# Third layer of a four-layer graph network: the dense node rows handled one step in two over both mean aggregations, instead of one a step in the first

### Which function is being tuned?

```python
def _mean_aggr(x, src, dst, n):
    s = segment_sum(x[src], dst, n)
    cnt = segment_sum(ones(src.shape[0]), dst, n)
    return s / maximum(cnt, 1.0)[:, None]

def _sage(x, src, dst, Wl, b, Wr):
    return _mean_aggr(x, src, dst, n) @ Wl.T + b + x @ Wr.T

h = relu(_sage(x, src, dst, W1l, b1, W1r))
out = _sage(h, src, dst, W2l, b2, W2r)
x = layernorm(x + out)          # x3, the input of the fourth layer
```

### What was edited?

Dense steps 0 to 24 are now done in `sage1` and dense steps 25 to 48 in `sage2`, in both at even steps only. `pipeline` learns stages of half rate (a stage with a first index runs at every second step), and all loops that hold one are unrolled by four. The stages' lags are as before. The dense stages' places in the lists: in `sage1` as before; in `sage2` ScalarE does the normalising between the edge's square root and its copies and the dense root last, VectorE does the dense shifts first and the dense moments last, and the dense load and store stand in the DMA queue between the loads, the dump and the store of the edge rows. Nothing else is changed.

```diff
@@ pipeline
-        for lag, stage, count in stages:
-            if 0 <= s - lag < count:
-                stage(step(s - lag))
+        for lag, stage, count, *half in stages:
+            t = s - lag
+            if half and t >= 0 and t % 2 == 0 and t // 2 < count:
+                stage(step(half[0] + t // 2))
+            elif not half and 0 <= t < count:
+                stage(step(t))
...
+def nodes_half(lag, stage, first, count):
+    return (lag, stage, count, first)
+def early_half(lag, stage):
+    return nodes_half(lag, stage, 0, EARLY_HALF)            # EARLY_HALF = 25
+def late_half(lag, stage):
+    return nodes_half(lag, stage, EARLY_HALF, DENSE_STEPS - EARLY_HALF)
...
@@ sync, sage1
-            pipeline(sp, DENSE_FULL, edges((0, load_own(L, L["tr_b"], x2_table, own_rows, L["own"])))
-                     + [nodes(0, load_nodes(D, y_nodes, 0, "n_row"))] + edges((1, dump))
-                     + [nodes(2, store_nodes(D, x3_table, SLOTS))] + edges((3, store)))
+            load_y, store_x3 = load_nodes(D, y_nodes, 0, "n_row"), store_nodes(D, x3_table, SLOTS)
+            pipeline(sp, STEPS, edges((0, load_own(L, L["tr_b"], x2_table, own_rows, L["own"])))
+                     + [early_half(0, load_y)] + edges((1, dump)) + [early_half(2, store_x3)] + edges((3, store)), per=4)
@@ sync, sage2
-            pipeline(sp, STEPS, edges((0, both), (1, dump), (4, store)))
+            pipeline(sp, LATE_LOOPED, edges((0, both)) + [late_half(0, load_y)] + edges((1, dump)) + [late_half(2, store_x3)]
+                     + edges((4, store)), per=4)
@@ scalar, sage1
-            pipeline(act, DENSE_FULL, edges((2, h1_rows), (1, sage_relu))
-                     + [nodes(1, normed_rows(D, "n", node_in, node_out, "n_row", "n_out"))]
-                     + edges((0, sage_copies)) + [nodes(0, roots(D, "n"))])
+            dense_x3, dense_root = normed_rows(D, "n", node_in, node_out, "n_row", "n_out"), roots(D, "n")
+            pipeline(act, STEPS, edges((2, h1_rows), (1, sage_relu)) + [early_half(1, dense_x3)]
+                     + edges((0, sage_copies)) + [early_half(0, dense_root)], per=4)
@@ scalar, sage2
-            pipeline(act, STEPS, edges((3, new_x3), (2, root), (0, sage_copies)))
+            pipeline(act, LATE_LOOPED, edges((3, new_x3), (2, root)) + [late_half(1, dense_x3)]
+                     + edges((0, sage_copies)) + [late_half(0, dense_root)], per=4)
@@ vector, sage1
-            pipeline(dve, DENSE_FULL, [nodes(1, shifts(D, "n"))] + edges((0, sums_and_means)) + [nodes(0, node_moments(D))], per=4)
+            dense_shifts, dense_moments = shifts(D, "n"), node_moments(D)
+            pipeline(dve, STEPS, [early_half(1, dense_shifts)] + edges((0, sums_and_means)) + [early_half(0, dense_moments)], per=4)
@@ vector, sage2
-            pipeline(dve, STEPS, edges((3, x3_shifts), (0, sources_landed), run[0], (2, x3_sums), run[1], (2, x3_moments), run[2], run[3],
-                                       (0, means)), per=4)
+            pipeline(dve, LATE_LOOPED, [late_half(1, dense_shifts)]
+                     + edges((3, x3_shifts), (0, sources_landed), run[0], (2, x3_sums), run[1], (2, x3_moments), run[2], run[3], (0, means))
+                     + [late_half(0, dense_moments)], per=4)
```

More of the change, by code:

```diff
@@ L41 @@
 DENSE_STEPS = DENSE_FULL + 1
-MAP_P = 125
+EARLY_HALF = 25
+LATE_LOOPED = 2 * (DENSE_FULL - EARLY_HALF)
 HEADS, HID = 4, 32
@@ L165, in pipeline @@
 def pipeline(eng, looped, stages, per=2):
-    longest = max(lag for lag, _, _ in stages)
+    longest = max(lag for lag, *_ in stages)
     def at(s):
-        for lag, stage, count in stages:
-            if 0 <= s - lag < count:
-                stage(step(s - lag))
+        for lag, stage, count, *half in stages:
[4 more added lines that the diff above has]
+                stage(step(t))
     first = (longest + 3) // 2 * 2 if per == 2 else (longest + 5) // 4 * 4
@@ L180, in pipeline @@
         for h in range(per):
-            for lag, stage, _ in stages:
+            for lag, stage, _, *half in stages:
                 t = first + h - lag
-                stage(Step(i * (per // 2) + t // 2, t % 2, t % 4, i + t // 4))
-    for s in range(first + per * loops, max(lag + count for lag, _, count in stages)):
+                if not half:
+                    stage(Step(i * (per // 2) + t // 2, t % 2, t % 4, i + t // 4))
+                elif t % 2 == 0:
+                    n = half[0] + t // 2
+                    stage(Step(i + n // 2, n % 2))
+    for s in range(first + per * loops, max(lag + count * (2 if half else 1) for lag, _, count, *half in stages)):
         at(s)
```

### What does the profiler show before the change?

One profiled execution on the slowest core, in us unless ns is written; L12 is line 12 of the kernel. 1 busy time (PEld: TensorE's weight loads), 2 busy tenths in 40 slices (PEclk: granted clock), 3 DMA queues, 4 the chain that ended last, 5 costly groups with the idle time before them and its releaser, 6 DMA issues. The chain is left out here.

```text
span 3610.0 us, 54024 instructions
## 1 busy us (share of the span) xinstructions
PE 1961.6 (54%) x9516; PEld 1501.5 (42%) x9516; DVE 2326.0 (64%) x8807; ACT 2102.6 (58%) x5382; POOL 1935.3 (54%) x1842
## 2 busy tenths in 40 slices
PE   4555655354554545776764666456664556534442
PEld 3555555233333323554542333245553555423331
DVE  5666666666666656777764555446655777688884
ACT  3666666444343435777765666523334666659996
POOL 6666666388888874333324444255544555315554
PEclk8777777677767667889887777867777777755555
DMA  5777777333333337999976777645554667634441
GB/s 163 237 236 236 237 236 237 128 61 62 61 62 62 62 45 255 322 324 326 319 280 198 264 269 261 210 146 181 176 175 156 226 226 237 208 100 130 131 131 59
DMA packets 325293, 670.80 MB, mean 186 GB/s; under 512 B 56388, under 2 KB 115911, under 8 KB 325228
## 3 DMA queue, kind: packets, MB, share of 16 engines
q1 hardware_dynamic: 244716, 554.40, 45.2%
q0 software_dynamic: 80512, 115.76, 14.7%
HBM read 347.18 MB, written 326.96 MB: 187 GB/s over the span
## 5 line engine op out<-in xcount | busy, mean ns | idle before, releaser
L1126 ACT ACTIVATE node_out<-node_in,n_shift,n_root 128x128 f32<-128x128 f32 (+1 forms) x1176 | 466.9, 484 | 0.4 <-DVE n_shift L1457 0.4
L683 POOL DMA_INDIRECT sums<-gat_sums,dst_safe_i x200 | 189.8, 949 | 328.0 <-DVE pre L1743 270.1
L749 POOL DMA_INDIRECT gat_sums<-sums,add_idx x200 | 328.8, 1644 | 68.0 <-issue 60.1
L801 POOL DMA_INDIRECT out_dram<-new_rows,out_index x200 | 199.8, 999 | 262.5 <-ACT new_rows L1126 211.5
L691 POOL DMA_INDIRECT src_rows<-x_table,row_i x208 | 206.0, 990 | 231.8 <-DVE acc L1493 65.3
L683 POOL DMA_INDIRECT src_rows<-in_x_dram,src_i x200 | 217.9, 1089 | 167.3 <-remote 105.3
L1440 DVE BATCH_NORM_STATS2 n_stats<-node_in 128x6 f32<-128x256 f32 (+1 forms) x784 | 279.4, 419 | 34.1 <-issue 15.8
L691 POOL DMA_INDIRECT sums<-x_table,row_i x192 | 191.1, 995 | 176.0 <-DVE acc L1493 76.2
L1135 ACT ACTIVATE t_a<-ps 128x512 f32<-128x512 f32 (+1 forms) x202 | 118.4, 586 | 279.1 <-PE ps L844 114.1
L844 PE MATMUL ps<-ident,msg 128*128 128x128 f32 x602 | 129.5, 353 | 270.4 <-DVE msg L1631 154.0
L844 PEld LDWEIGHTS ps<-ident,msg 128*128 128x128 f32 x602 | 90.0, 181 | 345.6 <-DVE msg L1631 168.8
(11 more groups left out here) (343 smaller groups left out, 6931.3 us busy)
## 6 DMA issues: line engine op xcount, KB each, us to landing
own_rows<-x_table SPq DMA_DIRECT2D x300, 256.0 KB
x_table<-node_out SPq DMA_DIRECT2D x144, 512.0 KB
acc_dump<-acc SPq DMA_DIRECT2D x200, 264.0 KB
node_in<-x_table SPq DMA_DIRECT2D x96, 512.0 KB
x_table<-new_rows SPq DMA_DIRECT2D x150, 256.0 KB
gat_sums<-node_x2t SPq DMA_DIRECT2D x49, 528.0 KB
node_sums<-gat_sums SPq DMA_DIRECT2D x48, 528.0 KB
node_in<-in_x_dram SPq DMA_DIRECT2D x48, 512.0 KB
```

The lines of the kernel that those rows point to most:

```text
L683: g_.indirect_dma_start(out=to[:, g.b, j, 0:width], out_offset=None, in_=tab, in_offset=bass.IndirectOffsetOnAxis(ap=indices(j), axis=0)). ...
L749: g_.indirect_dma_start(out=gat_sums[:, :], out_offset=bass.IndirectOffsetOnAxis(ap=add_idx[:, g.b, j:j + 1], axis=0), in_=sums[:, g.b, j, ...
L801: g_.indirect_dma_start(out=out[:, :], out_offset=bass.IndirectOffsetOnAxis(ap=at_tile(out_index, g, j), axis=0), in_=new_rows[:, g.b, j, ...
L1126: last = sc.activation(to[0:pn, g.b, j, :], rows[0:pn, g.b, j, 0:F], ACT.Identity, bias=NORM[k][2][0:pn, g.b, j:j + 1], scale=root[0:pn, j ...
```

### How long did it take before?

| | before |
|---|---|
| time, median of 3 runs | 3629.63 us (3622.93 to 3638.26) |
| the profiled execution's own time | 3611.74 us |
| its span in the trace | 3610.0 us |
| busy share: TensorE, VectorE, ScalarE, GpSimd | 54%, 64%, 58%, 54% |
| gathers of `sage1` / `sage2` begin, by their issue on GpSimd | shortly before 1930 us / 2346.70 us |

### What was predicted before the run?

The prediction took each pass to be bound by a ring of waits through the in-order streams, not by an engine. It summed 3629.6 - 36 (first pass) + 24 (second pass) = 3617 us, range 3582 to 3652 us.

### What happened to the run time?

Slower: a run takes 1.0% more time than it did.

| | before | after |
|---|---|---|
| time, median | 3630.85 us (3618.85 to 3655.21) | 3669.4 us (3665.12 to 3673.74) |
| ratio after / before, 95% interval | | 1.0102 (1.008 to 1.0123) |
| span of the profiled execution | 3610.0 us | 3671.9 us |
| first pass (`sage1`), first gather to first gather of the next pass | 427.6 us | 411.7 us |
| of it, first gather to last gather / behind the last gather | 376.9 / 50.7 us | 376.4 / 35.3 us |

A forecast was written before the change was run, and what follows sets the result against it.

The forecast's parts named there:

- 24 us lost: In `sage2`, 24 dense steps at 8.5 us where 7.4 stood, VectorE's shifts waiting for the root: 24 x 1.0 us lost.
- 36 us saved: In `sage1`, 25 of 50 steps lose their dense work and take 6.5 us instead of 7.94: 36 us saved.
- DMA traffic would matter little: DMA traffic falls from 263 GB/s in `sage1` and rises from 177 in `sage2`, expected to matter little.
- The way to a slower kernel that was named: `sage1` steps without dense work stay about 7.4 us, saving 13; dense `sage2` steps take 9.1, losing 41: 3657 us.
- the ring: In both passes, waits through the engines' in-order streams bind the steps; without dense work only transposes, copies, products: 6.5 us in `sage1`.

### Why was the prediction wrong?

The prediction was 3617 us, 3582 to 3652, with faster or no change the likely ends; the kernel became 1.0% slower, 3669.4 us against 3630.85.

**The main cause.** In the second aggregation VectorE makes the dense shifts first in its step and waits there for a square root that ScalarE takes last in its own, behind the copies of TensorE's transposes. With that one stage moved behind VectorE's sums and means, in the second pass only and nothing else touched, the ratio to the kernel before is 1.0003 (0.9978 to 1.0028) instead of 1.0102: the kernel is no slower than before. The second pass takes 413.5 us instead of 462.9, and from its first to its last gather 356.5 us instead of 408.9, where it had taken 358.6 before the change. With ScalarE's eight activations moved instead, the ratio is 1.0121 and the pass 461.4 us, so they are not it. Part of the loss may have come through TensorE's clock, which went with the wait: in 2400 to 2650 us it was 0.74 before, 0.67 after and 0.75 with the shifts moved, and TensorE's busy time a step 4.7, 5.3 and 4.8 us.

**The step that failed most: "24 us lost" in the second pass.** It took a dense step there as 8.5 us where 7.4 stood (1.1 us more, which the sum carried as 1.0) and the step beside it as before. The wait was seen and named, but it was priced as if the two steps of a pair were independent. The trace shows a pair of 17.46 us where two steps took 14.8. The pass lost 69.2 us, 50.3 us of them from its first to its last gather and 18.9 us behind it. VectorE, held at the head of one step, does the next two in a lump; both free their gather buffers almost at once, so GpSimd issues eight gathers in 9.80 us, and the copies that the root stands behind began only 2.04 us after this run ended, pair after pair. With the wait taken from the head the dense half costs the steps of this pass nothing (356.5 us for 358.6); so the 24 us was not the price of the work either.

**A term that the sum did not have: the ends of the passes.** Behind its last gather the first pass took 35.3 us where it had taken 50.7, and the second 54.0 where it had taken 35.1. The last dense load, for which VectorE waits 7 to 9 us while little else runs, moved from the one end to the other. How much of the 15.4 and 18.9 us is due to it, no run separates. All that the second pass still loses with the shifts moved, 413.5 us for 393.7, is at this end.

**"36 us saved" in the first pass was 15.9 us, and those by another way.** The step without dense work was estimated at 6.5 us where 7.94 stood. From first to last gather the pass took 376.4 us where it had taken 376.9, so in these two traces the steps did not become cheaper, and 15.4 of the 15.9 us lie at the end of the pass; that they made up part of the 36 us was luck. Two later traces of the same first pass, from kernels changed only in the second, show 366.7 and 368.5 us up to the last gather, some 10 us saved at most, on chips where the kernel before was itself 0.9% quicker. The 7.94 us a step was no true rate either: it was read from a stretch that ended 14 us behind the last gather. The steps do differ in their work, but the wait ties them into pairs: in 300 us VectorE waited 19 times for 7.6 us at the root, where it had waited 38 times for 2.8, and GpSimd issued its gathers in eights where it had issued fours. With both dense stages behind the edge work, and the gathers as they were, the pass takes 339.6 us up to its last gather, 37.3 less than before the change: the estimate fits this order. Which of the two stages does it in this pass was not separated. With the gathers paced by TensorE's transposes instead of VectorE's sums, in both kernels, the same split saves 28.9 us up to the last gather.

**That DMA traffic would matter little held.** The second pass went from 177 to 213 GB/s and was slow, and with the shifts moved it carried 251 GB/s (2400 to 2650 us) and was quick.

**The way to a slower kernel that was named** (a saving of 13 us in the first pass, a loss of 41 us in the second from VectorE's dense wait, 3657 us) had the sign and the wait right and came nearest, but both of its sizes were off: up to the last gather 0.5 us were saved and 50.3 lost, and the ends of the passes, which it left out too, gave 15.4 back and took 18.9. The range ended below the measured time.

**What stays open.** Why ScalarE, and with it the rest of the ring, mostly goes on only once a run of gathers has ended was not settled. It isn't TensorE's wait for the own rows: with that wait and their term left out the kernel took 3643.98 us, as much as the change, and 87.7 us of unexplained waits in 250 stayed. Spacing the gathers by TensorE's transposes removed most of them in the second pass and took 43.5 and 57 us off the two passes, but it also changes when everything behind it runs, so a direct hold by GpSimd is possible and not shown. Open as well is why, between two kernels with spaced gathers, the split still costs the second pass 66.4 us (339.5 to 405.9), although VectorE hardly waits for the dense root there (9.9 us in 280).

### What carries over to other kernels?

Work moved under another stage is not priced by its own busy time: ask which engine's in-order stream it will hold, and for whose result. A stage that waits for another engine's late result belongs behind the work that doesn't need it, above all at half rate, where here a wait at the head of every second step made the steps go in lumps of two. Measure the steps of a pass apart from its end: here nearly the whole gain of the first pass was at its end, and a rate from a stretch that reached past the last gather hid it. If buffers are freed in lumps, whatever fills them is issued in runs. Releasing the gather buffers by TensorE's transposes instead of VectorE's sums was worth 2.8% by itself to the kernel before (ratio 0.9715), with a higher granted clock beside it.

### What did the runs show of the hardware?

- Most of ScalarE's waits at TensorE's first transposes ended at a fixed distance from the end of GpSimd's gathers. In the kernel after, between 2412 and 2683 us, all but one of ScalarE's long unexplained waits ended 1.9 to 2.1 us after the end of a run of eight, however long TensorE's recorded work had been over; after runs of four in the kernel before it was mostly 1.1 us. Not all waits follow this: ScalarE's unexplained waits at `t_b` in the kernel before, 23.7 us in 2400 to 2650 us, mostly ended in the middle of a run. By the records TensorE's products of one pair of the first pass had ended at 2223.42 us and the relu that waits for them began at 2228.68 us, 1.90 us after a run that ended at 2226.78 us. That a run's end holds these waits is a pattern in time and was not shown to be a cause.
- The last dense load, over 106 partitions instead of 128, was slow. It was issued at 2742.97 us and VectorE could start on it at 2754.65 us, 11.7 us later, where a full one took 3.0 us (issued 2588.16, used 2591.20):

```profile
2754.65 1.42 DVE L1464 BATCH_NORM_STATS2 n_stats<-node_in 106x6 f32<-106x256 f32 x4 [9.11 <-DMA node_in<-y_nodes]
```

The Trainium skill (DMA: Bandwidth & Descriptors, Why a DMA increments its semaphore by 16 and not by 1) says that a transfer from this queue is spread over the largest number of DMA engines up to 16 that divides the slowest dimension of both its sides, here the partitions, which for 106 is 2. The trace agrees: the smaller transfer took almost four times as long, and from 2750 to 2754 us, when hardly anything else was in flight, the 16 DMA engines together were busy for 0.13 of the time, about two of them, and moved 52 GB/s:

```profile
core 0: us, PE busy (x) PEld busy (x) DVE busy (x) ACT busy (x) POOL busy (x), PEclk, DMA share, GB/s
2750.00:2754.00 4.00, 0.13 (x2) 0.00 (x0) 0.00 (x0) 0.00 (x0) 0.00 (x0) 0.84 0.13 52
```

Both kernels have this load once, VectorE waited 6.9 us for it before and 9.1 us after, so it explains little of the difference in total, but it stands at the end of the first pass before and of the second after.

- TensorE's granted clock moved with the order of the other engines' work. In the second pass (2400 to 2650 us) it was 0.74 before and 0.67 after, and 0.75 once VectorE's shifts were moved. In the first pass of the kernel before it was 0.80, and 0.96 with the gathers paced.
